# Scan states written to SBUF, factors in one PSUM pair, five PSUM banks for the side steps, and a table of steps per half unit

### What is the reference?

```python
x = x + attention(layernorm(x))       # 16 heads, latent 32, rotary, causal softmax
x = x + ffn(layernorm(x))             # below
x = x + mamba(layernorm(x))           # below
x = x + ffn(layernorm(x))             # the same weights
return x

# ffn: fq is quantize + dequantize to FP4 in blocks of 16; H, I = 256, 704
gate, up = fq(x) @ fq(w_gate).T, fq(x) @ fq(w_up).T
y = fq(silu(gate) * up) @ fq(w_down).T

# mamba, for each of the two directions (D_INNER 512, D_STATE 16)
xc = silu(causal_depthwise_conv(xs, conv_w, conv_b))            # 4 taps
dt, B_ssm, C_ssm = split(xc @ xproj_w)
dt = softplus(dt @ dt_w + dt_b)
dA = exp(dt[..., None] * A)
dBu = dt[..., None] * B_ssm[:, :, None, :] * xc[..., None]
h[t] = dA[t] * h[t-1] + dBu[t];  y[t] = sum_n h[t] * C_ssm[t]
y = y + xc * D_skip
# then: y = (concat(y_fwd, y_back) @ merge_w) * silu(z) @ out_w + residual
```

### What was edited?

- The scan writes its states over `dBu` in SBUF instead of over the factors in PSUM. The product with C then reads two SBUF operands. Each unit has one scan and one product over 1024 elements, where every third unit had two of each over 512.
- The factors always use PSUM banks 0 and 1. Both exponentials of a unit wait for the scan before it; they waited for the products of the two units before.
- The sum moves to bank 2, and the side steps have banks 3 to 7. Attention turns over three score banks instead of two. In the FFN, "gate" and "up" get two banks each, so "up" is multiplied ahead of silu; `hq` is transposed in two halves through one bank.
- The convolution of the second direction gets a buffer of its own, is tapped at preparation steps 13 to 16 instead of 22 to 25, and preparation has 32 steps instead of 38.
- `pace` takes the number of steps of every half unit from a table, where it spread them evenly over a number of half units for each stage.

(Lines that only rename a bank or a buffer are left out.)

```diff
@@ -44,8 +44,8 @@
-YB = 3
-SB = (4, 5, 6, 7)
+YB = 2
+SB = (3, 4, 5, 6, 7)
@@ -145,22 +145,29 @@
-MERGE_N, FFN_N, LAT_N, ATT_N, PREP_N = 18, 53, 26, NS + 3, 38
+MERGE_N, FFN_N, LAT_N, ATT_N, PREP_N = 18, 53, 26, NS + 3, 32
...
-HALVES = {"merge": 10, "ffn": 14, "lat": 14, "att": 44, "early": 10, "late": 18}
+VISITS = {
+    "merge": (1, 6, 0, 1, 0, 1, 0, 2, 2, 5),
+    "ffn2": (2, 4, 1, 5, 0, 11, 2, 6, 4, 3, 5, 2, 3, 5),
+    "lat": (1, 3, 0, 3, 0, 1, 2, 2, 1, 5, 1, 1, 1, 3, 2),
+    "att": (0, 2, 2, 0, 2, 2, 2, 0, 3, 3, 2, 1, 1, 3, 0, 2, 1, 1, 1, 1, 1, 0,
+            3, 1, 0, 1, 4, 1, 1, 2, 1, 3, 1, 2, 2, 1, 2, 0, 3, 1, 2, 1, 2, 1),
+    "ffn1": (4, 3, 7, 7, 1, 2, 5, 4, 4, 5, 3, 4, 4),
+    "early": (1, 3, 2, 2, 2, 1, 6, 2, 0, 6),
+    "late": (0, 1, 0, 0, 0, 0, 0, 0, 0, 1, 0, 2, 3, 0, 0, 0, 0),
+}
...
-    c, n = b >= 1, b + 1 < B
-    stages = [(MERGE_N, HALVES["merge"])]
-    if c:
-        stages += [(FFN_N, HALVES["ffn"])]
-    if n:
-        stages += [(LAT_N, HALVES["lat"]), (ATT_N, HALVES["att"]), (FFN_N, HALVES["ffn"]),
-                   (PREP_EARLY, HALVES["early"]), (PREP_N - PREP_EARLY, HALVES["late"])]
-    out = [(i + 1) * v // h - i * v // h for v, h in stages for i in range(h)]
+    stages = ["merge"]
+    if b >= 1:
+        stages += ["ffn2"]
+    if b + 1 < B:
+        stages += ["lat", "att", "ffn1", "early", "late"]
+    out = [n for s in stages for n in VISITS[s]]
@@ -279,7 +286,7 @@
-        xc = area(DT, T)
+        xc = [area(DT, T), arena[:, at_xT + CK * T:W].rearrange("p (a b) -> p a b", b=T)]
@@ -381,14 +388,6 @@
-        def unit_banks(K):
-
-            return ((0, 1), (0, 2), (1, 2))[K % 3]
-
-        def first_free(K):
-
-            return 1 if K % 3 == 1 else 0
-
@@ -661,31 +660,31 @@
-                        if d == 7:
+                        if d == 5:
...
-                                            psum[:, SB[0]:SB[1] + 1, 0:FH], ALU.mult).then_inc(V.sem, V.mark("h", b, f, t))
-                        if d == 8:
+                                            psum[:, SB[2]:SB[3] + 1, 0:FH], ALU.mult).then_inc(V.sem, V.mark("h", b, f, t))
+                        if d == 6:
...
-                        if d == 9:
+                        if d == 7:
...
-                        if d == 10:
+                        if d == 8:
...
-                        if d == 11:
+                        if d == 9:
...
-                        if d == 12:
+                        if d == 10:
...
-                            v.tensor_tensor(x[:, t], x[:, t], psum[:, SB[3], 0:C], ALU.add
+                            v.tensor_tensor(x[:, t], x[:, t], psum[:, SB[4], 0:C], ALU.add
@@ -715,7 +714,7 @@
-                        bank = SB[(i - 1) % 2]
+                        bank = SB[(i - 1) % 3]
@@ -764,7 +763,7 @@
-                    for s, first in ((0, 11), (1, 24)):
+                    for s, first in ((0, 11), (1, 17)):
@@ -774,7 +773,7 @@
-                                v.scalar_tensor_tensor(xc[:, m], xs[:, m, o:o + T], w_conv[:, s, m, k:k + 1], xc[:, m],
+                                v.scalar_tensor_tensor(xc[s][:, m], xs[:, m, o:o + T], w_conv[:, s, m, k:k + 1], xc[s][:, m],
@@ -841,29 +840,15 @@
-                    lo, hi = unit_banks(K)
-                    if hi == lo + 1:
-                        a2 = psum[:, lo:hi + 1].rearrange("p e t -> p (e t)")
-                        b2 = dBu[K % SLOTS].rearrange("p e t -> p (e t)")
-                        if back:
-                            a2, b2 = a2[:, ::-1], b2[:, ::-1]
-                        v.tensor_tensor_scan(a2, a2, b2, 0.0, ALU.mult, ALU.add).then_inc(V.sem, V.mark("scan", K))
-                    else:
-                        for e, bank in enumerate((lo, hi)):
-                            a2, b2 = psum[:, bank], dBu[K % SLOTS][:, e]
-                            if back:
-                                a2, b2 = a2[:, ::-1], b2[:, ::-1]
-                            v.tensor_tensor_scan(a2, a2, b2, 0.0, ALU.mult, ALU.add
-                                                 ).then_inc(V.sem, V.mark("scan", K))
+                    factors = psum[:, 0:2].rearrange("p e t -> p (e t)")
+                    states = dBu[K % SLOTS].rearrange("p e t -> p (e t)")
+                    if back:
+                        factors, states = factors[:, ::-1], states[:, ::-1]
+                    v.tensor_tensor_scan(states, factors, states, 0.0, ALU.mult, ALU.add).then_inc(V.sem, V.mark("scan", K))
...
-                    if hi == lo + 1:
-                        v.tensor_tensor(dBu[K % SLOTS], psum[:, lo:hi + 1], bc[K % BCS][:, 1], ALU.mult
-                                        ).then_inc(V.sem, V.mark("hc", K))
-                    else:
-                        for e, bank in enumerate((lo, hi)):
-                            v.tensor_tensor(dBu[K % SLOTS][:, e], psum[:, bank], bc[K % BCS][:, 1, e], ALU.mult
-                                            ).then_inc(V.sem, V.mark("hc", K))
+                    v.tensor_tensor(dBu[K % SLOTS], dBu[K % SLOTS], bc[K % BCS][:, 1], ALU.mult
+                                    ).then_inc(V.sem, V.mark("hc", K))
@@ -892,7 +877,7 @@
-                        if i == tile_at(t) + 13:
+                        if i == tile_at(t) + 11:
@@ -1027,22 +1012,24 @@
-                        if d == 3:
+                        if d == 2:
...
-                        if d == 15:
-                            a.wait_ge(E.sem, E.at("hqT", b, f, t))
+                        if d == 13:
+                            a.wait_ge(E.sem, E.at("hqT", b, f, t, 0))
...
-                            copy(hqT[:, t % 2, 0:4], psum[:, SB[2]].rearrange("p (a b) -> p a b", b=P))
-                            copy(hqT[:, t % 2, 4], psum[:, SB[3], 0:P])
-                            copy(hqT[0:FR, t % 2, 5], psum[0:FR, SB[3], P:2 * P], "hqT_sb", b, f, t)
+                            copy(hqT[:, t % 2, 0:4], psum[:, SB[4]].rearrange("p (a b) -> p a b", b=P), "hqT_sb", b, f, t, 0)
+                        if d == 15:
+                            a.wait_ge(E.sem, E.at("hqT", b, f, t, 1))
+                            copy(hqT[:, t % 2, 4], psum[:, SB[4], 0:P])
+                            copy(hqT[0:FR, t % 2, 5], psum[0:FR, SB[4], P:2 * P], "hqT_sb", b, f, t, 1)
@@ -1081,7 +1068,7 @@
-                            nc.scalar.activation(pr[:, slot, e * kl:e * kl + kl], psum[:, SB[j % 2], e * kl:e * kl + kl],
+                            nc.scalar.activation(pr[:, slot, e * kl:e * kl + kl], psum[:, SB[j % 3], e * kl:e * kl + kl],
@@ -1095,13 +1082,13 @@
-                    nc.scalar.activation(xc[:, m], xs[:, m, o:o + T], ACT.Identity, bias=b_conv[:, s, m:m + 1],
+                    nc.scalar.activation(xc[s][:, m], xs[:, m, o:o + T], ACT.Identity, bias=b_conv[:, s, m:m + 1],
@@ -1122,11 +1109,11 @@
-                    for s, first in ((0, 18), (1, 31)):
+                    for s, first in ((0, 18), (1, 24)):
...
-                                nc.scalar.activation(xc[:, m], xc[:, m], ACT.Silu).then_inc(A.sem, A.mark("xc", n, s, m))
+                                nc.scalar.activation(xc[s][:, m], xc[s][:, m], ACT.Silu).then_inc(A.sem, A.mark("xc", n, s, m))
@@ -1139,10 +1126,10 @@
-                    if 22 <= i < 22 + DT:
-                        if i == 22:
-                            a.wait_ge(s_kept_xc[0], 16 * (n + 1))
-                        tap(1, i - 22)
+                    if 13 <= i < 13 + DT:
+                        if i == 13:
+                            a.wait_ge(G.sem, G.at("residual", n))
+                        tap(1, i - 13)
@@ -1205,30 +1192,22 @@
-            def early(K):
-                if K % NQ == 0:
+            def factors(K, e):
+
+                b, p, q, s, m = unit(K)
+                if q == 0 and e == 0:
...
-                if K >= 2:
-                    a.wait_ge(V.sem, V.at("hc", K - 2))
-                b, p, q, s, m = unit(K)
-                e = first_free(K)
-                nc.scalar.activation(psum[:, unit_banks(K)[e]], dt[:, (K // NQ) % 2], ACT.Exp,
-                                     scale=neg_a[:, s, m, 2 * q + e:2 * q + e + 1]).then_inc(A.sem, A.mark("dA", K, 0))
-
-            def late(K):
-                if K >= 1:
-                    a.wait_ge(V.sem, V.at("hc", K - 1))
-                b, p, q, s, m = unit(K)
-                e = 1 - first_free(K)
-                nc.scalar.activation(psum[:, unit_banks(K)[e]], dt[:, (K // NQ) % 2], ACT.Exp,
-                                     scale=neg_a[:, s, m, 2 * q + e:2 * q + e + 1]).then_inc(A.sem, A.mark("dA", K, 1))
+                if K >= 1 and e == 0:
+                    a.wait_ge(V.sem, V.at("scan", K - 1))
+                nc.scalar.activation(psum[:, e], dt[:, (K // NQ) % 2], ACT.Exp,
+                                     scale=neg_a[:, s, m, 2 * q + e:2 * q + e + 1]).then_inc(A.sem, A.mark("dA", K, e))
...
-            early(0)
-            late(0)
+            factors(0, 0)
+            factors(0, 1)
@@ -1236,10 +1215,10 @@
```

(64 more changed lines are left out.)

### What does the profiler show before the change?

The page is one execution under the profiler, slowest core; times in us unless marked ns, Lnnn a source line. Parts: engine busy times, 40 slices in busy tenths (PEclk is TensorE's granted clock), DMA queues, the critical chain, the costliest instruction groups (busy, mean ns, idle before and its releaser), DMA issues.

```text
span 4943.3 us, 39901 instructions
## 1 busy us (share of the span) xinstructions
PE 3769.8 (76%) x13522; PEld 1960.2 (40%) x13522; DVE 3207.9 (65%) x3874; ACT 1954.8 (40%) x3692; POOL 1928.2 (39%) x1122
## 2 busy tenths in 40 slices
PE   5865877778777887678877787777877788767657
PEld 5542433344433444234432444433433345323213
DVE  2244666776667766666677666767666766666784
ACT  0434543335433354434534244333543335443331
POOL 0213533535334443345334354343533444334561
PEclk9987998889888998899988899888998889989888
DMA  3004443633435343443336244263343534344670
GB/s 72 1 5 152 133 129 122 224 96 134 136 120 185 117 129 114 159 153 130 127 102 215 91 140 137 94 213 96 134 136 120 185 113 132 115 156 152 202 252 30
DMA packets 195610, 649.49 MB, mean 131 GB/s; under 512 B 26061, under 2 KB 37328, under 8 KB 189264
## 3 DMA queue, kind: packets, MB, share of 16 engines
q1 hardware_dynamic: 195408, 646.95, 40.4%
HBM read 595.52 MB, written 51.38 MB: 131 GB/s over the span
## 4 chain that ended last, share of the span: by engine, by line
PE 46%; DVE 29%; ACT 9%; issue 7%; POOL 5%; DMA 3%; SPq 1%; ACTq 0%; POOLq 0%; DVEq 0%
PE banks L1258 20%; PE banks L1498 9%; DVE banks L850 7%; PE banks L1435 5%; PE banks L1287 4%; PE banks L1263 4%; DVE sb_arena L861 4%; DVE banks L856 4%; ACT sb_arena L1022 3%; POOL sb_arena L985 3%; PE banks L1411 3%; DVE sb_arena L865 2%; ACT banks L1223 2%; DMA sb_arena<-rows_bc 2%; DVE sb_arena L777 2%
## 5 line engine op out<-in xcount | busy, mean ns | idle before, releaser
L985 POOL TENSOR_TENSOR sb_arena<-sb_arena 128x1024 f32<-128x1024 f32 x512 | 1213.4, 2370 | 2308.0 <-PE banks L1498 1350.9
L1498 PE MATMUL banks<-sb_arena,sb_ident 128*128 128x512 f32 x2048 | 1143.6, 687 | 449.7 <-DVE sb_arena L861 208.8
L1223 ACT ACTIVATE banks<-sb_arena,sb_neg_a 128x512 f32<-128x512 f32 x512 | 353.2, 690 | 1644.3 <-DVE sb_arena L861 1082.3
L850 DVE TENSOR_TENSOR_SCAN banks<-banks,sb_arena 128x1024 f32<-128x1024 f32 x341 | 781.4, 2291 | 156.6 <-ACT banks L1223 121.8
L1498 PEld LDWEIGHTS banks<-sb_arena,sb_ident 128*128 128x128 f32 x2048 | 410.1, 214 | 988.3 <-issue 371.4
L1022 ACT ACTIVATE sb_arena<-banks 128x512 f32<-128x512 f32 (+4 forms) x752 | 375.0, 519 | 909.2 <-PE banks L1263 658.5
L1263 PE MATMUL banks<-sb_ident,sb_arena 128*128 128x128 f32 (+1 forms) x2082 | 348.3, 297 | 415.2 <-POOL sb_arena L899 157.0
L1263 PEld LDWEIGHTS banks<-sb_ident,sb_arena 128*128 128x128 f32 (+1 forms) x2082 | 251.8, 150 | 625.7 <-ACT sb_arena L1022 194.5
L722 DVE TENSOR_REDUCE sb_nmax<-banks 128x1 f32<-128x512 f32 (+3 forms) x352 | 224.6, 638 | 386.1 <-PE banks L1438 386.0
L856 DVE TENSOR_TENSOR_SCAN banks<-banks,sb_arena 128x512 f32<-128x512 f32 x342 | 399.9, 1215 | 67.7 <-ACT banks L1223 63.3
L861 DVE TENSOR_TENSOR sb_arena<-banks,sb_arena 128x1024 f32<-128x1024 f32 x341 | 415.1, 1217 | 3.8
(11 more groups left out here) (130 smaller groups left out, 4621.5 us busy)
## 6 DMA issues: line engine op xcount, KB each, us to landing
sb_arena<-rows_bc SPq DMA_DIRECT2D x512, 1024.0 KB, 5.5
kept_xc<-sb_arena SPq DMA_DIRECT2D x16, 1024.0 KB, 7.8
kept_z<-sb_arena SPq DMA_DIRECT2D x16, 1024.0 KB, 4.5
sb_arena<-kept_z SPq DMA_DIRECT2D x64, 256.0 KB, 6.0
sb_arena<-kept_xc SPq DMA_DIRECT2D x64, 256.0 KB, 5.9
kept_zs<-sb_arena SPq DMA_DIRECT2D x8, 1024.0 KB, 8.9
sb_arena<-kept_zs SPq DMA_DIRECT2D x8, 1024.0 KB, 11.1
sb_xin<-in_x SPq DMA_DIRECT2D x8, 512.0 KB, 8.2
```

The lines of the kernel that those rows point to most:

```text
L850: v.tensor_tensor_scan(a2, a2, b2, 0.0, ALU.mult, ALU.add).then_inc(V.sem, V.mark("scan", K))
L985: nc.gpsimd.tensor_tensor(dBu[K % SLOTS], u[:, p % 2].unsqueeze(1).to_broadcast([P, 2, T]), bc[K % BCS][:, 0], ALU.mult).then_inc(G.sem, G ...
L1223: nc.scalar.activation(psum[:, unit_banks(K)[e]], dt[:, (K // NQ) % 2], ACT.Exp, scale=neg_a[:, s, m, 2 * q + e:2 * q + e + 1]).then_inc(A ...
L1498: mm = pe.matmul(psum[:, YB], ident[:, :], dBu[K % SLOTS][:, e], start=(q == 0 and e == 0), stop=(q == NQ - 1 and e == 1))
```

### How long did it take before?

| what | value |
|---|---|
| median of three runs | 4946.05 us (4943.73 to 4961.77) |
| the profiled execution | 4945.22 us, span 4943.3 us |
| TensorE busy (matmul) | 3769.8 us, 76% |
| VectorE busy | 3207.9 us, 65% |
| ScalarE busy | 1954.8 us, 40% |
| GpSimd (POOL) busy | 1928.2 us, 39% |
| mean granted TensorE clock | 0.896 |
| one factor exponential (ACT, 128x512) | mean 690 ns and 680 ns |
| chain that ended last | PE 46%; DVE 29%; ACT 9%; issue 7%; POOL 5%; DMA 3% |

### Did it help?

The edit saved 7.9% of the run time.

The changed kernel takes 4560.28 us (median of four runs, 4557.65 to 4561.67), against 4949.26 us for the kernel before in the same session: a ratio of 0.921, with a 95% interval of 0.9191 to 0.9229. It is 389 us faster. The forecast was 4836 us, with 4680 as its lower end.

The account below looks back on a forecast made before the run. No engine was full; the chain scan, product, sum, next product on POOL, threaded between side steps, was taken to bound the kernel. 4946 - 185 (waits, shorter instructions) + 75 (held products) = 4836 us, between 4680 and 4970.

Parts of the forecast that it names:

- The table of steps I take as neutral: Steps per half unit: table credited with no gain or loss, though some half units get up to 11 steps, others none.
- Waits credited by half, -185 us: Whole kernel: shorter instructions and removed waits total 369 us; half credited, as waits lie behind one another and TensorE is busy.
- held products, +75 us: VectorE product with both inputs in SBUF: 240 us held while POOL runs, a third of it put on the path.
- waits for factors: Scans waiting for factors, 185 us: waiting only for the scan before would remove about 120 us.
- for scores: Attention: a third bank for the scores would remove 100 of 386.0 us of waits.
- for the convolution's taps: Preparation: the second direction's convolution, with its own buffer and earlier start, would remove 100 of 160.9 us of waits.
- One scan and one product in place of two each: Every third unit on VectorE: undivided scan saves 24 us, undivided product 25 us.
- The FFN, left without a row: FFN: "up" ahead of silu had no row in the profile, so got no term and stayed in the range.
- Products held behind POOL (GpSimd), 240 us forecast: VectorE products with two SBUF inputs: 512 x 0.39 x 1.2 us held, with POOL busy 39% of the time.
- The way to the other side: Products meet POOL in nearly every unit, all 512 lose 0.5 us or more, 120 us saved: about 5080 us; slower 0.26.

### Why was the prediction wrong: the table of steps was taken as neutral?

The main cause of the 389 us is the table of steps per half unit, together with the parts that make it pay. With everything of the change in place but the steps spread evenly, the kernel took 4863 us; with the table it took 4560. With the table alone on the kernel before it took 4893 against 4958 us. So the table is worth 65 us on the old kernel and 303 us on the new one, and the parts without the table are worth 89 us. Added up, table alone and parts alone give 154 us; together they give 389. The remaining 235 us belong to neither.

| kernel | us | against the kernel before, timed beside it |
|---|---|---|
| scan part alone (states to SBUF, factors in one pair of banks) | 4965 | +12 |
| table alone | 4893 | -65 |
| scan part and table | 4870 | -80 |
| all but the table | 4863 | -89 |
| all, but states in PSUM and factors that wait for the product | 4805 | -145 |
| all but the new FFN steps | 4741 | -212 |
| all but the third score bank | 4599 | -354 |
| all | 4560 | -389 |

**"The table of steps I take as neutral": this step failed.** The forecast priced waits one by one from the old trace and left the table out of the sum, with the remark that it leaves some half units with 11 steps and others with none. All engines run side steps and scan work in one fixed program order, so the table decides what each engine has to do next while another is late. When each unit kept its number of steps, but split evenly before and after its product, the kernel took 4623 us; so 241 of the 303 us lie in how many steps stand between scans, and 62 in the place of the product. No single wait carries the gain: from even steps to the table VectorE's idle time fell from 1454 to 1101 us, mostly over eight kinds of waits that fell by 31 to 76 us each.

**Waits credited by half, -185 us, and held products, +75 us: a net of -110 us.** Without the table the kernel gained 89 us, so this sum was near for the kernel that the forecast had in mind, and 279 us short for the one that was built. That it was so near is in part luck, since its terms are off in both directions. With even steps, waits for factors fell by 77 us (120 forecast), for scores by 56 (100), and for the convolution's taps by 109 (100). With the table they fell by 115, 89 and 152 us. One scan and one product in place of two each were forecast to save 49 us; by busy time it is about 19, because the halves overlap: a pair of half scans takes 399.9 / 171 = 2.34 us, and not 2 x 1.215. And the waits in the FFN, which had no term, fell by 137 us with even steps. Halving the sum took for granted that one wait is replaced by another. With even steps that was so in part: the waits named here fell by 379 us, VectorE's idle time by 281 us, and its busy time rose by 204. With the table the same waits fell by 568 us, the idle time fell by 634 us, from 1735 to 1101, and the busy time rose by 249.

**The FFN, left without a row: a term was missing.** The forecast named "up", multiplied ahead of silu, and left it to the range. With the old FFN steps in the changed kernel the time was 4741 us, 181 more. Rows of the old trace pointed there: VectorE waited for the down projection (first line) and for "up" (second line; us, times, longest):

```profile
DVE sb_x L688 <- PE banks L1258: 210.1, 64, 9.6
DVE sb_arena L667 <- PE banks L1258: 127.4, 43, 6.4
```

After the change the same two waits are:

```profile
DVE sb_x L687 <- PE banks L1237: 87.5, 18, 9.1
DVE sb_arena L666 <- PE banks L1237: 37.0, 19, 5.0
```

That is a fall of 213 us that had no term in the sum. FFN 1 takes 97 us before, 98 us with the table and the old steps, 95 us with the new steps and even pace, and 82 us with both; VectorE is busy 69 to 73 us of it in each case. In FFN 2 the same four are 87.5, 84.6, 79.4 and 74.8 us, so that there the new steps pay without the table too.

**Products held behind POOL (GpSimd), 240 us forecast: right in mechanism and nearly in size.** The product with two SBUF inputs went from 1217 to 1606 ns in the mean, 512 x 389 ns = 199 us; with even steps it took 1712 ns, 253 us more. One held product in the changed kernel's timeline (start, us, engine), VectorE first:

```profile
2302.93 2.56 DVE L850 TENSOR_TENSOR sb_arena<-sb_arena 128x1024 f32<-128x1024 f32 x1
```

and POOL:

```profile
2302.05 2.35 POOL L970 TENSOR_TENSOR sb_arena<-sb_arena 128x1024 f32<-128x1024 f32 x1 [2.45 <-DMA sb_arena<-rows_bc]
```

POOL ends at 2304.40, and the product at 2305.49, 1.09 us later; a product that nothing holds takes 1.16 us at least. It stood until POOL was through. In the whole trace 207 of the 512 products took more than 1.3 us, and each of them ended 1.08 to 1.09 us after the POOL instruction that ran at its start. With the states in PSUM, so that the product has one input there, none of the 512 took more than 1.23 us, although 67 of them began in the midst of the same POOL product. The Trainium skill, page "SBUF — State Buffer", section "Who interferes with whom", says that a VectorE instruction with two SBUF inputs contends with a GpSimd instruction that reads SBUF, and the page's section "Summary: rules for kernel authors" says that the second one to issue fully blocks until the first finishes. The trace agrees with both, by these numbers. The third of it that the forecast put on the path, +75 us (a third of 240 is 80), isn't shown by any run by itself.

**Was the write to SBUF worth it?** Alone, no: with the scan part by itself the kernel took 4965 us. The scans waited 121 us less for factors, and scans and products took 218 us more busy time, which is the products held behind POOL less what the undivided instructions save. Over the whole span VectorE was 178 us more busy and 153 us less idle. In the whole change, yes, against one other arrangement: with the states in PSUM again, so that the factors wait for the product, the kernel took 4805 us, 245 us more, although no product was held. Scans then waited 371 us for factors instead of 71. The likely link is that factors which come right after the scan let ScalarE, and with it TensorE, go on to the side steps that the table puts behind; this is argued, not shown, since that run also moved the exponentials in ScalarE's order. The factors in three banks, as in the kernel before, were not run with the rest of the change; with the sum and five side banks they would need nine banks of eight. So the 245 us are not the price of the write to SBUF alone.

**Where the 235 us of joint gain lie.** The lengths of the stages in four traces (us per sequence, medians; joint is what the last kernel gains beyond the two in the middle added up):

| stage | before | all but the table | table alone | all | joint |
|---|---|---|---|---|---|
| latents | 58.7 | 60.7 | 59.9 | 60.1 | 1.8 |
| attention | 178.1 | 175.2 | 175.2 | 161.5 | 10.8 |
| FFN 1 | 96.7 | 95.0 | 100.3 | 82.2 | 16.4 |
| preparation | 112.5 | 109.0 | 110.1 | 101.1 | 5.5 |
| merge | 53.0 | 54.5 | 49.3 | 50.2 | 0.6 |
| FFN 2 | 87.5 | 79.4 | 82.9 | 74.8 | 0.0 |

Seven times the sum of 35 us is 246 us, near the 235. In attention about 10 us need the scan part and the table: with these two alone it took 165.4 us. In FFN 1 the new steps and the table need each other. For preparation the partner stays open, since the convolution's buffer was not put back alone.

**The way to the other side didn't come.** The forecast's strongest case for a slower kernel was that products and POOL meet in nearly every unit, at 0.5 us or more each. They met in 207 of 512, at 0.39 us per unit in the mean, and the idle time saved is larger.

### What carries over to other kernels?

Where all engines run several streams of work in one fixed order, treat the places at which the streams are merged as a part of the kernel that has its own price, and measure it alone; here it moved 303 of 389 us. Removing waits and moving the merge points can pay jointly: tune the places again after each structural change, and don't judge a structural change at the old places alone. Here all parts but the table gave 89 us with even steps and 324 us with the table in place. To forecast such a change, book the in-order engine that is next to full as busy plus idle per stage, and ask how near to its busy time the stage can come: FFN 1 ended at 82 us with 73 us busy.

### What did the runs show of the hardware beyond that?

TensorE's granted clock was higher with the table. In attention, with the same work, TensorE was busy 148.9 us of 175 at a mean granted clock of 0.94 of full speed (2.4 GHz) with even steps, and 140.4 us of 161 at 0.99 with the table. The rows of the windows, even steps first, the changed kernel second and the kernel before last (length, then busy us of PE, PEld, DVE, ACT and POOL with instruction counts, then clock, DMA share, GB/s):

```profile
2279.00:2454.00 175.00, 148.90 (x799) 84.51 (x797) 116.91 (x116) 95.84 (x239) 88.14 (x45) 0.94 0.43 139
```

```profile
2154.00:2315.00 161.00, 140.42 (x798) 80.41 (x795) 113.58 (x114) 96.60 (x240) 85.40 (x45) 0.99 0.47 154
```

```profile
2316.00:2495.00 179.00, 145.24 (x794) 82.64 (x792) 110.84 (x130) 95.23 (x236) 80.22 (x45) 0.96 0.42 138
```

Of the 14 us that the stage lost, 8.5 are TensorE's own busy time. Busy time and clock go together: 148.9 x 0.94 = 140.0, and 140.4 x 0.99 = 139.0. Over the whole span TensorE's busy time fell from 3756.1 to 3653.6 us for nearly the same matmuls, and the mean granted clock rose from 0.891 to 0.917. So a part of the table's gain comes with a higher clock. Why it was higher isn't shown: no run changed the clock by itself, and the kernel before had 0.96 in a longer stage in which TensorE was busy for a smaller share than with even steps.

A `tensor_scalar` of VectorE, with one SBUF tensor as input, was held too. The one on 44 elements that makes the quantization scales has a mean of 778 ns in the changed kernel and 456 ns before, for the same 70 instructions; half of them took 0.19 us in both. One of them in the kernel before, and the POOL product that had started 0.02 us ahead of it:

```profile
2521.72 2.38 DVE L550 TENSOR_SCALAR sb_q_s<-sb_q_amax 128x44 f32<-128x44 f32 x1
2521.70 2.35 POOL L985 TENSOR_TENSOR sb_arena<-sb_arena 128x1024 f32<-128x1024 f32 x1 [10.45 <-PE banks L1498]
```

The same section of the Trainium skill names `tensor_scalar` among the instructions that can take the pair of ports that VectorE shares with GpSimd; the trace agrees, with these numbers.
